# Feed-forward weights of a decoder layer: loaded as permuted blocks and turned on VectorE, in place of transposes on TensorE

**Trace summary.** One profiled execution on the slowest core, in us unless ns is written; L12 is line 12 of the kernel. 1 busy time (PEld: TensorE's weight loads), 2 busy tenths in 40 slices (PEclk: granted clock), 3 DMA queues, 4 the chain that ended last, 5 costly groups with the idle time before them and its releaser, 6 DMA issues.

```text
span 482.5 us, 11304 instructions
## 1 busy us (share of the span) xinstructions
PE 469.9 (97%) x4304; PEld 390.9 (81%) x4304; DVE 398.5 (83%) x716; ACT 268.9 (56%) x467; POOL 267.3 (55%) x284
## 2 busy tenths in 40 slices
PE   8999999999999999999999999999999999999995
PEld 7877887878888888888888888888888888778774
DVE  2678788888888888988888979888888889998666
ACT  4572647845384638354836483557446636386335
POOL 3377645855395539554945593569356534156403
PEclk9999999999999999999999999999999999999999
DMA  7945100230023002400240034002102300000004
GB/s 264 350 173 176 44 3 1 88 132 2 1 88 130 0 0 87 130 0 0 87 130 0 0 88 129 0 11 108 55 0 63 72 23 1 2 0 1 1 2 175
DMA packets 29138, 31.57 MB, mean 65 GB/s; under 512 B 6321, under 2 KB 16817, under 8 KB 29114
## 3 DMA queue, kind: packets, MB, share of 16 engines
q1 hardware_dynamic: 29114, 31.25, 20.4%
HBM read 29.15 MB, written 2.10 MB: 65 GB/s over the span
## 4 chain that ended last, share of the span: by engine, by line
PE 86%; DVE 5%; SPq 4%; DMA 1%; ACT 1%; issue 1%; POOL 1%; ACTq 0%; POOLq 0%
PE bank L272 26%; PE bank L274 25%; PE bank L273 25%; PE bank L380 7%; SPq L217 2%; PE bank L389 2%; DMA WQr<-in_L_xattn_wq_dram 1%; PE bank L278 1%; DVE VWl L1196 1%; SPq L221 0%; DVE X L1394 0%; DVE BST L1244 0%; PE bank L414 0%; SPq L220 0%; DVE X L1299 0%
## 5 line engine op out<-in xcount | busy, mean ns | idle before, releaser
L1820 POOL TENSOR_TENSOR QS<-QS,SIN 128x512 f32<-128x512 f32 x64 | 83.1, 1299 | 113.7 <-ACT QS L826 113.3
L272 PE MATMUL bank<-XTh,WQh 128*128 128x512 f32 x256 | 100.9, 394 | 0.0
L1196 DVE TENSOR_TENSOR VWl<-bank,VWh 64x512 fp32r<-64x512 f32 x128 | 88.0, 688 | 14.8 <-ACT VWh L826 13.2
L274 PE MATMUL bank<-XTh,WQl 128*128 128x512 f32 x256 | 99.8, 390 | 0.0
L273 PE MATMUL bank<-XTl,WQh 128*128 128x512 f32 x256 | 99.7, 390 | 0.0
L826 ACT ACTIVATE VWh<-bank 64x512 fp32r<-64x512 f32 x128 | 75.9, 593 | 24.9 <-PE bank L274 22.5
L826 ACT ACTIVATE QS<-bank 128x512 f32<-128x512 f32 x64 | 38.3, 598 | 70.0 <-PE bank L274 69.9
L272 PEld LDWEIGHTS bank<-XTh,WQh 128*128 128x128 f32 x256 | 48.1, 188 | 10.4 <-DVE QR L1339 0.2
L274 PEld LDWEIGHTS bank<-XTh,WQl 128*128 128x128 f32 x256 | 48.1, 188 | 10.2
L1327 DVE TENSOR_TENSOR bank<-bank,COS 128x512 f32<-128x512 f32 x64 | 44.6, 698 | 13.8 <-ACT QS L826 12.8
L273 PEld LDWEIGHTS bank<-XTl,WQh 128*128 128x128 f32 x256 | 48.1, 188 | 9.7
(11 more groups left out here) (175 smaller groups left out, 952.6 us busy)
## 6 DMA issues: line engine op xcount, KB each, us to landing
WQr<-in_L_xattn_wq_dram SPq DMA_DIRECT2D x8, 1024.0 KB, 5.5
WOr<-in_L_xattn_wo_dram SPq DMA_DIRECT2D x8, 1024.0 KB, 5.3
KVr<-in_L_xattn_wk_dram SPq DMA_DIRECT2D x8, 256.0 KB, 4.9
KVr<-in_L_xattn_wv_dram SPq DMA_DIRECT2D x8, 256.0 KB, 5.2
out_dram<-X SPq DMA_DIRECT2D x8, 256.0 KB, 2.0
X<-in_x_dram SPq DMA_DIRECT2D x3, 512.0 KB, 10.3
WQr<-in_L_attn_w_dram SPq DMA_DIRECT2D x4, 256.0 KB, 5.5
WOr<-in_L_attn_w_dram SPq DMA_DIRECT2D x4, 256.0 KB, 5.7
```

What stands on the lines that cost most here:

```text
L272: pe.matmul(o, lh, rh, start=start, stop=False)
L274: return pe.matmul(o, ll, rh, start=False, stop=stop)
L1196: return dve.tensor_tensor(o, i, f32(hi), ALU.subtract)
L1820: pool.tensor_tensor(q, q, SIN[:, :].unsqueeze(1).broadcast_to([P, 2, S]), ALU.mult)\
```

**Old kernel.**

| | before |
|---|---|
| median of 3 runs | 484.44 us (484.01 to 485.0) |
| span of the profiled execution, first to last instruction | 482.5 us |
| PE busy | 469.9 us (97%) |
| DVE busy | 398.5 us (83%) |
| ACT busy | 268.9 us (56%) |
| POOL busy | 267.3 us (55%) |
| chain that ended last | PE 86%, DVE 5%, SPq 4% |
| mean granted TensorE clock | 0.998 |

**Computes.**

```python
def _L0_xattn_ref(query, key, value, mask, wq, wk, wv, wo, curr_seq_pos):
    # query (4, 256, 512), key = value = context (4, 64, 512), 32 query heads, 8 groups
    q = (query @ wq).reshape(bs, sq, HQ, DK).transpose(0, 2, 1, 3)
    k = (key @ wk).reshape(bs, sk, HKV, DK)
    v = (value @ wv).reshape(bs, sk, HKV, DV)
    ...
    q = apply_rope(q, pos)
    k = apply_rope(k, curr_seq_pos + jnp.arange(sk))
    scores = jnp.einsum('bhqd,bhkd->bhqk', q, k) / scale
    attn = jax.nn.softmax(scores + m[:, None, :, :], axis=-1)
    out = jnp.einsum('bhqk,bhkd->bhqd', attn, v)
    return out.transpose(0, 2, 1, 3).reshape(bs, sq, HQ * DV) @ wo

def _L0_ffn_ref(x, W, b, A, B, router_W, router_b):
    # W (512, 512), A (8, 16, 512), B (8, 512, 16), router_W (8, 512)
    q = x[:, Q_START:Q_END, :].mean(axis=1)
    routing = softmax(q @ router_W.T + router_b, axis=-1)
    base = x @ W.T + b
    t = jnp.einsum('bsd,erd->bser', x, A)
    lora = jnp.einsum('bser,eor,be->bso', t, B, routing) * SCALING
    return base + lora

x = _layernorm(x + _L0_attn_ref(x, w1, w2, b2, sparse_mask))
x = _layernorm(x + _L0_xattn_ref(x, ctx, ctx, mask, wq, wk, wv, wo, 0))
x = _layernorm(x + _L0_ffn_ref(x, W, b, A, B, router_W, router_b))
```

**Modification.** The four weights go into a tile of their own, FT. Six pieces of 128x512 (four of W, one each of the LoRA factors A and B) are loaded one by one during the loop into its slice 6 (STAGE), in blocks that a transpose of 32x32 blocks brings to their place, and VectorE turns one piece in each iteration. W of the router, 8x512, is loaded transposed, element by element. The seven `weight_transpose` calls, six `f_raw` copies and VectorE's `f_lo` are gone. WQr is half as large and is loaded twice per group; `w2` of the first sublayer goes to FT, and so do the context rows. SyncE's loop over the groups is written out, and VectorE's too.

```diff
-        WQr = sb("WQr", [P, C, G * DK])
+        WQr = sb("WQr", [P, C, 2 * DK])
-        CTX = sb("CTX", [P, 2, D])
+        FT = sb("FT", [P, 7, D])
...
+        W2R, CTX, STAGE = FT[:, 0:C, :], FT[:, C:C + 2, :], FT[:, 6, :]
+        LORA_A, LORA_B, PIECES = 4, 5, 6
+
+        def ff_blocks(piece):
+
+            if piece < C:
+                src = fW.rearrange("(j r) (c i s) -> c i r j s", r=32, i=4, s=32)
+                return [(STAGE[32 * i:32 * i + 32, :].rearrange("r (j s) -> r j s", s=32), src[piece, i, :, :, :])
+                        for i in range(4)]
+            if piece == LORA_A:
+                src = fA.rearrange("e r d -> (e r) d").rearrange("(m r) (t i s) -> i t r m s", r=32, i=4, s=32)
+                return [(STAGE[32 * i:32 * i + 32, t * P:(t + 1) * P].rearrange("r (m s) -> r m s", s=32), src[i, t, :, :, :])
+                        for i in range(4) for t in range(C)]
+            src = fB.rearrange("(i e) (j o) r -> i e o j r", e=2, o=32)
+            return [(STAGE[32 * i:32 * i + 32, :].rearrange("o (j e r) -> o e j r", e=2, r=R)[:, e, :, :], src[i, e, :, :, :])
+                    for i in range(4) for e in range(2)]
+
+        N_BLOCKS = (4, 8, 12, 16, 32, 40)
...
-            with sp.Fori(1, HKV) as g:
-                kv_at, q_at = sp.snap(g * DK), sp.snap(g * G * DK)
-                sp.wait_ge(sm["wkv_lo"], 2 * g)
-                load(KVr[:, 0, :, :], rows(wk)[:, :, bass.ds(kv_at, DK)], "wk_in")
-                load(KVr[:, 1, :, :], rows(wv)[:, :, bass.ds(kv_at, DK)], "wv_in")
-                sp.wait_ge(sm["wq_lo"], g * G)
-                load(WQr[:, :, :], rows(wq)[:, :, bass.ds(q_at, G * DK)], "wq_in")
-                sp.wait_ge(sm["wo_lo"], g * G)
-                load(WOr[:, :, :], rows(wo[bass.ds(q_at, G * DK), :]), "wo_in")
-            sp.wait_ge(sm["wq_lo"], HKV * G)
-            load(WQr[:, :, :], rows(fW), "fw_in")
+            sp.wait_ge(sm["wq_lo"], 2)
+            load_wq(0, 1)
+            sp.wait_ge(sm["wkv_lo"], 2)
+            load_kv(1)
+            for c in range(C):
+                sp.dma_start(RWT[:, c, :], rW[:, c * P:(c + 1) * P].rearrange("e p -> p e"),
+                             allow_slow_non_contiguous=True).then_inc(sm["rw_in"], 16)
+            sp.wait_ge(sm["tr_mm"], 7)
+            load_piece(0)
+            for g in range(HKV - 1):
+                sp.wait_ge(sm["wq_lo"], G * (g + 1))
+                load_wq(g + 1, 0)
+                if 0 < g < PIECES:
+                    sp.wait_ge(sm["ft_turned"], g)
+                    load_piece(g)
+                sp.wait_ge(sm["wo_lo"], G * (g + 1))
+                load_wo(g + 1)
+                if g + 2 < HKV:
+                    sp.wait_ge(sm["wkv_lo"], 2 * (g + 2))
+                    load_kv(g + 2)
+                sp.wait_ge(sm["wq_lo"], G * (g + 1) + 2)
+                load_wq(g + 1, 1)
...
-            pe.wait_ge(sm["q_rot"], n_rot(LAST, 3, 1))
-            weight_transpose(0)
-            pe.wait_ge(sm["q_rot"], n_rot(LAST, 2, 0))
-            weight_transpose(1)
...
             def f_hi(j):
-                act.wait_ge(sm["f_mm"], j + 1)
+                if j == 0:
+                    act.wait_ge(sm["ft_turned"], PIECES)
                 if j < 4:
                     act.wait_ge(sm["q_mm"], n_rot(LAST, 2 + j // 2, 1))
-                    copy(f_part(WQh, j), split2(bank[:, F_BANKS[j], :])).then_inc(sm["f_hi"], 1)
+                    copy(f_part(WQh, j), split2(FT[:, j, :])).then_inc(sm["f_hi"], 1)
...
-            def f_raw(j):
-                act.wait_ge(sm["f_mm"], j + 1)
-                if j > 1:
-                    act.wait_ge(sm["f_lo"], j - 1)
-                copy(CTX[:, j % 2, :], bank[:, F_BANKS[j], :]).then_inc(sm["f_raw"], 1)
...
+            def ft_turn(piece):
+
+                dve.wait_ge(sm["ft_in"], 16 * N_BLOCKS[piece])
+                dve.transpose(FT[:, piece, :], STAGE).then_inc(sm["ft_turned"], 1)
...
-            with dve.Fori(1, LAST) as g:
+            for g in range(1, LAST):
                 q_cos(g, 0, 0)
...
                 q_cos(g, 0, 1)
+                ft_turn(g - 1)
                 mask_scores(g - 1, 2)
```

More of the change, by code:

```diff
@@ L111, in decoder_layer @@
         T_BANKS, A_BANKS = (7, 7, 7, 7), (7, 6, 6, 7, 6, 3, 7, 6)
-        names = """mask_in ctx_in_ b2_in rope_in wq_in wo_in wk_in wv_in fw_in fa_in fbm_in rw_in rb_in
+        names = """mask_in ctx_in_ b2_in rope_in wq_in wo_in wk_in wv_in rw_in rb_in
         fb_in amask_in stored ident ones_set w2t_mm w2t_hi w2t_lo w1_hi w1_lo_first w1_lo_rest b2_hi b2_lo tr_mm tr_hi tr_lo
@@ L118, in decoder_layer @@
         t_mm pt_hi pt_lo vw_mm vw_hi vw_lo pv_mm
-        f_mm f_hi f_raw f_lo tile_sum mean_out lg_mm lg_step lg_exp r_out rt_mm rt_out tt_mm ts_out ts_hi ts_lo
+        ft_in ft_turned f_hi f_lo tile_sum mean_out lg_mm lg_step lg_exp r_out rt_mm rt_out tt_mm ts_out ts_hi ts_lo
         fy_mm fy_out bias_in s_begun""".split()
@@ L169, in wq_split, with wq_raw @@
             return wq_pair(w, h // 2).rearrange("p c (f a i) -> p c f a i", f=2, a=2)[:, :, :, h % 2, :]
-        def wq_head(w, h):
-            return w[:, :, h * DK:(h + 1) * DK].rearrange("p c (f i) -> p c f i", f=2)
+        def wq_raw(h):
+            return WQr[:, :, h % 2 * DK:(h % 2 + 1) * DK].rearrange("p c (f i) -> p c f i", f=2)
         def y_bank(t):
@@ L203, in split2 @@
             return ap.rearrange("p (c n) -> p c n", c=2)
-        F_BANKS = (2, 0, 2, 0, 2, 3, 0)
+        W2R, CTX, STAGE = FT[:, 0:C, :], FT[:, C:C + 2, :], FT[:, 6, :]
[13 more added lines that the diff above has]
+        N_BLOCKS = (4, 8, 12, 16, 32, 40)
         LORA_BANKS, ROUTE_BANK = (4, 5), 5
@@ L219, in _ @@
             for c in range(C):
-                sp.dma_start(WQr[:, :, c * P:(c + 1) * P], rows(w2)[:, :, c * P:(c + 1) * P]).then_inc(w2_in[c], 16)
+                sp.dma_start(W2R[:, :, c * P:(c + 1) * P], rows(w2)[:, :, c * P:(c + 1) * P]).then_inc(w2_in[c], 16)
                 sp.dma_start(WOr[:, c, :], rows(w1)[:, c, :]).then_inc(w1_in[c], 16)
@@ L236, in _, with load_kv, load_wq @@
             load(RB[:, :], rb.rearrange("(a n) -> a n", a=1).broadcast_to([B, E]), "rb_in")
-            sp.wait_ge(sm["w2t_mm"], C)
-            load(WQr[:, :, :], rows(wq)[:, :, 0:G * DK], "wq_in")
+            def load_kv(g):
+                load(KVr[:, 0, :, :], rows(wk)[:, :, g * DK:(g + 1) * DK], "wk_in")
+                load(KVr[:, 1, :, :], rows(wv)[:, :, g * DK:(g + 1) * DK], "wv_in")
+            def load_wq(g, pair):
+                at = (G * g + 2 * pair) * DK
+                load(WQr[:, :, :], rows(wq)[:, :, at:at + 2 * DK], "wq_in")
@@ L239, in _, with load_wo, load_piece @@
+            def load_wo(g):
+                load(WOr[:, :, :], rows(wo[g * G * DK:(g + 1) * G * DK, :]), "wo_in")
+            def load_piece(piece):
+                for part, src in ff_blocks(piece):
+                    load(part, src, "ft_in")
+            load_wq(0, 0)
             sp.wait_ge(sm["w1_lo_first"], 1)
             sp.wait_ge(sm["w1_lo_rest"], C - 1)
-            load(WOr[:, :, :], rows(wo[0:G * DK, :]), "wo_in")
-            with sp.Fori(1, HKV) as g:
-                kv_at, q_at = sp.snap(g * DK), sp.snap(g * G * DK)
-                sp.wait_ge(sm["wkv_lo"], 2 * g)
-                load(KVr[:, 0, :, :], rows(wk)[:, :, bass.ds(kv_at, DK)], "wk_in")
-                load(KVr[:, 1, :, :], rows(wv)[:, :, bass.ds(kv_at, DK)], "wv_in")
-                sp.wait_ge(sm["wq_lo"], g * G)
-                load(WQr[:, :, :], rows(wq)[:, :, bass.ds(q_at, G * DK)], "wq_in")
-                sp.wait_ge(sm["wo_lo"], g * G)
-                load(WOr[:, :, :], rows(wo[bass.ds(q_at, G * DK), :]), "wo_in")
@@ L251, in _ @@
-            sp.wait_ge(sm["wq_lo"], HKV * G)
-            load(WQr[:, :, :], rows(fW), "fw_in")
-            sp.wait_ge(sm["wo_lo"], HKV * G)
[L254 to L258, removed]
+            load_wo(0)
@@ L285, in w2_transpose @@
                 for t in range(C):
-                    m = pe.transpose(bank[:, W2_BANKS[c], t * P:(t + 1) * P], WQr[:, t, c * P:(c + 1) * P], ID[:, :])
+                    m = pe.transpose(bank[:, W2_BANKS[c], t * P:(t + 1) * P], W2R[:, t, c * P:(c + 1) * P], ID[:, :])
                 m.then_inc(sm["w2t_mm"], 1)
@@ L435, in attend @@
                 m.then_inc(sm["pv_mm"], 1)
[L437 to L448, removed]
             def x2_tile(t):
@@ L489, in logits @@
                 pe.wait_ge(sm["mean_out"], 1)
-                pe.wait_ge(sm["f_lo"], 7)
+                pe.wait_ge(sm["rw_in"], 16 * C)
                 for c in range(C):
@@ L740, in _ @@
             value_out(LAST, 6, 3)
-            pe.wait_ge(sm["q_rot"], n_rot(LAST, 3, 1))
-            weight_transpose(0)
-            pe.wait_ge(sm["q_rot"], n_rot(LAST, 2, 0))
-            weight_transpose(1)
             pe.wait_ge(sm["vw_lo"], n_vw(LAST, 5))
             attend(LAST, 1)
-            pe.wait_ge(sm["f_raw"], 1)
-            weight_transpose(2)
```

(58 more changed lines are left out.)

**Effect.** New time over old: 0.9985, so close to no change.

The changed kernel takes 483.27 us (median of 21 runs, 482.49 to 484.47) against 484.07 us for the kernel before (21 runs, 483.07 to 485.0). The ratio is 0.9985, with an interval of 0.9978 to 0.9992: about 0.8 us, or 0.15%, faster. The profiled execution spans 481.8 us, against 482.5 us before.

The account below looks back on a forecast made before the run. TensorE, busy for all 54.00 us of the loop stretch, was taken as the bound. Transposes of 1.1 us plus about 1 us of gaps gave 2.1 us off the end, with some tenths at most in the loop: 482.4 us, range 481.0 to 484.6.

Parts of the forecast that it names:

- from what it waits for at the two ends: Claim that only work taken from TensorE's own stream, or from its waits at the two ends, can shorten the kernel.
- The loop: Group loop: one added VectorE turn in each of six iterations, where VectorE idles 0.55 us; TensorE notices some tenths at most.
- The turn: In the loop: VectorE turns one 128x512 block in each of six iterations, estimated at 0.7 us.
- The small-block loads: In the loop: the loads of small blocks have an iteration to land.
- the slower end that was named: Loop: weight loads or scores held up half a microsecond in each of six iterations, 485.4 us; slower by over 0.2%: 0.11.
- The transposes ahead of the last wait for VWl: Last group: the first twelve transposes gain little, as TensorE waits another 0.81 us at 430.45 for VWl and VectorE sets the pace.
- 1.1 us of transposes and about 1 us of gaps: 2.1 us: Behind the VWl wait at 430.45: transposes removed from TensorE plus gaps, together 2.1 us off the end.
- the gaps: Second normalization: VectorE's gaps of 0.40 and 0.62 us before TS can close, counted as about 1 us.

**Why the prediction was right in its direction and wrong in its reasons.**

The forecast was 482.4 us, 2.1 us faster than the 484.44 us known then, in a range of 481.0 to 484.6 us, and it gave 0.75 to a gain of over 0.2%. The kernel takes 483.27 us against 484.07 us: inside the range, but a gain of 0.15%, under half of the forecast, in the class (within 0.2%) that was given 0.14, and from another place. That the time came out in the range is luck: a gain that the forecast did not contain stood in for one that failed to come.

**The main cause: the gain comes from the start.** WQr became half as large to make room, so its first load is 512 KB in place of 1 MB. Before, ScalarE stood 1.50 us behind that load with the first GELU queued after it; now the GELU starts at 27.35 in place of 29.05 us, and at the entry of the loop TensorE leads by 1.69 us. With that one load halved in the kernel before, and every transpose left on TensorE, the time fell from 484.32 to 483.21 us (ratio 0.9970, 0.9958 to 0.9981). So this one load is worth as much as the whole change, and the rest of the change comes to about nothing (483.27 us against 483.21 us). The prediction did not look at the start at all: it read "from what it waits for at the two ends" and then worked out one end.

**The loop: right.** It was predicted that TensorE would notice some tenths at most. The turn takes 0.71 us (0.7 was estimated), VectorE waits 0.2 us in all before the six of them, and TensorE's lead over the kernel before shrinks from 1.69 to 1.45 us over the whole loop. Whether the turns did that is not shown, as executions differ by more up to the last group. The small-block loads do land in time, 1.7 to 2.3 us each at the median; the slower end that was named, loads or scores held up by half a microsecond in each iteration, did not happen.

**The transposes ahead of the last wait for VWl gain little: right as a sum, with a cost that was not seen.** The prediction counted twelve there; the trace has all sixteen of W ahead of that wait, at 421.96, 424.67 and 427.64 us, and twelve others behind it. From the first wait for VWl in the last group to the last one, TensorE takes 9.29 us before (421.16 to 430.45) and also 9.29 us with the transposes gone and eight whose results are not read in their place (418.49 to 427.78), or with none at all where the clock held (420.14 to 429.43). VectorE does set the pace. But those transposes filled a pause, and without them TensorE's granted clock falls to half, from 422.5 to 425.9 us in the profiled execution: the same stretch then takes 10.07 us (419.71 to 429.78). In the changed kernel 8 of 21 executions have a mean clock of 0.994 or 0.995 and a median of 484.17 us, the other 13 (0.997 or more) one of 483.03 us, so it seems to fall in some only. The Trainium skill, "TensorE: Matmul & The Clock Gate", section "What's actually happening", says that the clock is gated by how busy the engine has been lately, between two rates, and that the moment of the change is run-variable. The trace agrees with the two rates (0.63 us and 0.39 us for the same matmul), and the 21 executions, in which the mean clock differs, do not speak against the second. By that rule work in the pause should keep the clock up; the 7 executions with eight unread transposes there, all at 0.997 or more, agree, though 7 are few against a share of 8 in 21.

**The step that failed: "1.1 us of transposes and about 1 us of gaps: 2.1 us".** The forecast took both terms off the stretch between the last wait for VWl and the wait for X behind it. The kernel before takes 19.17 us there. Without the transposes, and where the clock held (with the eight unread ones in the pause), it takes 18.79 us: 0.38 us less, not 2.1. Two things were wrong.

First, the gaps are no term of their own. In that stretch of the kernel before TensorE has no wait, and VectorE's gaps of 0.40 and 0.62 us are its waits for ScalarE's XTh, made from tiles that TensorE delivers later by its transposes: the two terms are one time, seen on two engines, and were counted twice. This is seen where GpSimd holds up neither kernel, with VH written in one-column instructions in both. With the transposes on TensorE, and the halved load, the stretch then takes 18.52 us (482.62 us in all), and VectorE's gaps are 0.24 and 0.62 us; with the transposes gone it takes 17.57 us (481.94 us in all), and no wait is listed at either place. The transposes and the gaps together are worth 0.95 us, close to the 1.1 us put down for the transposes alone.

Second, a new wait came in. VectorE's instruction for VH, which took 0.16 and 0.17 us for the first two pairs of tiles in the kernel before, is held until GpSimd's running instruction ends: for 0.58 and 0.74 us in the changed kernel's profile, for 0.23 and 0.78 us where the clock held. GpSimd's work on the weights starts at other times, because it no longer waits for ScalarE's six raw copies, and it now covers those two moments. Of the 0.95 us this takes 0.57 us and leaves the 0.38 us. The same hold stood in the trace before, as 0.85 us for VH at 446.72, and was not looked into; without it the kernel before, with the halved load, takes 18.52 us in place of 19.17 us for the stretch.

**The sum, in the profiled executions:** 1.45 us gained by the last group, 0.78 us lost to the clock (10.07 less 9.29), 0.09 us gained behind it (19.17 less 19.08), 0.76 us in all; the spans differ by 0.7 us.

What stays open: why the stretch before the last group varies by more than a microsecond between kernels with the same start (418.49 to 420.14 us in the four kernels that have the changed start), and how often the clock falls with a pause of that length; no run was made for either. Much of the first is there by the entry of the loop: where the changed kernel's trace has 0.63 us of TensorE waiting for "issue", that with the eight unread transposes lists no wait, and it leads by about 1 us from there on.

**What to carry to other kernels.**

When a change makes room by shrinking a buffer, look at what that does to the first load of it: an engine that stands behind a big load (1.50 us here) also holds back the work queued behind it. Work taken off an engine inside a wait gains nothing there and may have been keeping TensorE's clock up. Before gaps are counted as gains, ask what makes them: a gap that another engine's work causes is the same time as that work, and only one of the two can be gained. And when one engine's work moves, look at what it now covers: here GpSimd's shift turned two short VectorE instructions into long ones.

**What the runs showed of the hardware that was not expected.**

- VectorE's two-column TENSOR_SCALAR on float32 in SBUF is held until GpSimd's running TENSOR_TENSOR ends (0.23 to 0.85 us in place of 0.16 us, by how much of that instruction is left), while a pair of one-column ones beside the same GpSimd work takes 0.21 us.
- Behind two pauses of 0.64 and 1.05 us in TensorE's work the granted clock fell to half from 422.5 to 425.9 us; 8 of 21 executions show the lower mean clock, at a median 1.14 us above the other 13 (484.17 less 483.03 us). In the profiled execution with the one-column VH, with the same two pauses, it stayed at 1.00.
- The router's weights, loaded transposed in single elements, take 4.4 us for each 4 KB, and nothing waits for them.
- The turn of a 128x512 float32 block in 32x32 blocks takes 0.71 us on VectorE, as long as an ordinary operation of that size.
